# A hybrid block on one core: the order of work between the first FFN and the key searches

## The edit

On VectorE all four groups of rows are brought back and normalized before the first rotation; the fourth stood between the second and the third rotation. TensorE and ScalarE take the fourth group's transposes and deviations, the early logits and the early exponentials in an order to match. The third unit's logits, exponentials and key stand ahead of the gates and gated values on TensorE, ScalarE and GpSimd. The steps of batch two's rotation on GpSimd begin at step 3 of the loop and no longer at step 0. No operation is added, removed or resized.

```diff
-LATE_STEPS = 14
+LATE_STEPS, LATE_FROM = 14, 3
@@ the order of banks @@
         plan_rope(0, "dve")
+        bk.add(("xT", 2, 3), "act")
         plan_rope(1, "dve")
-        bk.add(("xT", 2, 3), "act")
+        plan_early_logits(0)
         plan_rope(2, "dve")
-        plan_early_logits(0)
         plan_early_logits(1)
         plan_rope(3, "dve")
+        plan_early_logits(2)
         for t in range(TILES):
             bk.add(("vg", t), "act", 3)
-        plan_early_logits(2)
@@ GpSimd @@
             third_part(0)
+            key(0)
             third_part(1)
-            key(0)
             third_part(2)
             key(1)
             third_part(3)
+            key(2)
             for t in range(TILES):
                 gated_value(t)
 ...
-                for n in share(range(len(LATE)), LATE_STEPS, j):
+                for n in share(range(len(LATE)), LATE_STEPS, j - LATE_FROM):
                     late_rope(n)
 ...
-                if j + AHEAD < NU:
+                if AHEAD0 <= j + AHEAD < NU:
                     key(j + AHEAD)
@@ ScalarE @@
             transposed(2, 1)
+            deviations(2, 2)
             indexer_rows(0)
             indexer_rows(1)
-            deviations(2, 2)
+            deviations(2, 3)
             transposed(2, 2)
+            transposed(2, 3)
             first_part(0)
             first_part(1)
             second_part(0)
-            deviations(2, 3)
-            transposed(2, 3)
+            early_expk(0)
             first_part(2)
             second_part(1)
-            early_expk(0)
             early_expk(1)
             first_part(3)
             second_part(2)
             second_part(3)
+            early_expk(2)
             for t in range(TILES):
                 gates(t)
             act.wait_ge(sg_ready, 3 * TILES)
             act.sem_inc(act_freed, 3)
-            early_expk(2)
@@ TensorE @@
             rope(0)
+            transposes(2, 3)
             rope(1)
-            transposes(2, 3)
+            early_logits(0)
             rope(2)
-            early_logits(0)
             early_logits(1)
             rope(3)
+            early_logits(2)
             for t in range(TILES):
                 k = bk.fill(pe, ("vg", t))
 ...
-            early_logits(2)
@@ VectorE @@
             ffn(0)
-            experts_back(0, 0)
-            experts_back(0, 1)
-            experts_back(0, 2)
+            for g in range(GROUPS):
+                experts_back(0, g)
 ...
             rest(0)
-            experts_back(0, 3)
             rotate(2)
```

## The program it belongs to

```python
x = x + attn_a(layernorm(x))     # linear attention, 16 heads of 64
x = x + ffn(layernorm(x))        # top-1 routing to 8 experts, 128 -> 512 -> 128
x = x + attn_b(layernorm(x))     # indexed sparse attention, below
x = x + ffn(layernorm(x))        # the same experts

# attn_b: 4 indexer heads choose 32 keys per query, 16 heads of 8 attend to them
match = sigmoid(q_I @ k_I.T + gate_bias)      # x sigmoids that do not change the order within a row
top_idx = top_k(where(causal, match, -inf), with the first 4 keys always in)
q, k = rotary(x @ W_q.T), rotary(x @ W_k.T)
v = (x @ W_v.T) * sigmoid(x @ W_gv.T)
o = softmax(q @ k.T / sqrt(8) + bias(top_idx)) @ v
out = (o * sigmoid(x @ W_go.T)) @ W_o.T
```

## The kernel as it stood

| | before |
|---|---|
| median of 3 runs | 897.98 us |
| profiled execution | 898.24 us, span 896.5 us |
| VectorE (DVE) busy | 651.1 us (73%) |
| TensorE (PE) busy | 667.8 us (74%) |
| ScalarE (ACT) busy | 485.5 us (54%) |
| GpSimd (POOL) busy | 405.1 us (45%) |

### Profiler output for the unedited kernel

The page is one execution under the profiler, slowest core; times in us unless marked ns, Lnnn a source line. Parts: engine busy times, 40 slices in busy tenths (PEclk is TensorE's granted clock), DMA queues, the critical chain, the costliest instruction groups (busy, mean ns, idle before and its releaser), DMA issues. The chain is left out here.

```text
span 896.5 us, 17660 instructions
## 1 busy us (share of the span) xinstructions
PE 667.8 (74%) x5739; PEld 379.9 (42%) x5818; DVE 651.1 (73%) x1926; ACT 485.5 (54%) x1020; POOL 405.1 (45%) x753
## 2 busy tenths in 40 slices
PE   5953397378698898898898898897898897634960
PEld 4752274133244344444444444443443455522740
DVE  4269222469699999999999999999999965691311
ACT  4327033148476676676676676676775774270320
POOL 4213300617888865545555455454554530052005
PEclk9955599689899899999999999999998999555995
DMA  8600211347100090020220200300400023002113
GB/s 247 243 0 19 80 39 33 97 113 178 31 2 2 12 242 1 22 57 1 44 34 2 64 14 2 75 3 2 77 1 2 1 91 99 1 25 84 30 35 91
DMA packets 45089, 49.21 MB, mean 55 GB/s; under 512 B 4500, under 2 KB 35076, under 8 KB 44868
## 3 DMA queue, kind: packets, MB, share of 16 engines
q1 hardware_dynamic: 42948, 43.85, 18.8%
q0 software_dynamic: 2048, 4.20, 1.5%
HBM read 25.78 MB, written 16.74 MB: 47 GB/s over the span
## 5 line engine op out<-in xcount | busy, mean ns | idle before, releaser
L1763 DVE MAX8 top<-W1s 128x8 f32<-128x1024 f32 (+7 forms) x256 | 194.4, 760 | 12.4 <-POOLq L772 3.7
L1074 ACT ACTIVATE W2s<-PS 128x512 f32<-128x512 f32 x288 | 169.1, 596 | 58.6 <-PE PS L1136 55.9
L1136 PE MATMUL PS<-arena 128*128 128x256 bf16 (+7 forms) x896 | 187.1, 290 | 10.7 <-issue 6.2
L1765 DVE MATCH_REPLACE8 W1s<-top,W1s 128x1024 f32<-128x1024 f32 (+7 forms) x256 | 190.1, 742 | 0.0
L1778 DVE CUSTOM_DVE_ANT_0 larger<-PS,GAIN 128x512 bf16<-128x512 f32 (+7 forms) x256 | 108.8, 448 | 25.5 <-PE PS L1136 20.0
L1136 PE MATMUL PS<-W2s,VA 128*9 128x128 f32 x2304 | 112.8, 279 | 12.3 <-ACT W2s L1074 11.2
L1082 ACT ACTIVATE GAIN<-PS 128x512 f32<-128x512 f32 (+4 forms) x176 | 91.4, 519 | 36.7 <-PE PS L1136 21.8
L1136 PEld LDWEIGHTS PS<-arena 128*128 128x128 bf16 (+1 forms) x896 | 89.1, 113 | 51.2 <-issue 8.4
L1136 PE MATMUL PS<-ident_b,BIAS 128*128 128x512 bf16 x210 | 82.9, 395 | 2.3 <-ACT W2s L1074 2.0
L687 POOL DMA_INDIRECT XN<-YS,pos x32 | 30.3, 947 | 119.8 <-DMA YS<-arena 110.7
L806 POOL CAST mh<-mx 128x4 bf16<-128x4 f32 x64 | 12.9, 201 | 139.4 <-DVE mx L1778 139.2
(11 more groups left out here) (194 smaller groups left out, 1177.8 us busy)
## 6 DMA issues: line engine op xcount, KB each, us to landing
arena<-stacks SPq DMA_DIRECT2D x32, 192.0 KB
W1s<-in_L_ffn_W_dram SPq DMA_DIRECT2D x2, 2048.0 KB, 8.9
big<-big SPq DMA_DIRECT2D x32, 128.0 KB, 2.4
stacks<-arena SPq DMA_DIRECT2D x8, 384.0 KB, 2.6
XS<-arena SPq DMA_DIRECT2D x1, 2112.0 KB, 18.7
stacks<-arena SPq DMA_DIRECT2D x8, 256.0 KB, 2.9
arena<-XS SPq DMA_DIRECT2D x14, 128.0 KB, 2.4
YS<-arena SPq DMA_DIRECT2D x14, 128.0 KB, 1.8
```

Source lines behind the costliest of these rows:

```text
L1074: act.activation(PROB[n % 4], PS[:, 4 + n % 2, :], ACT.Exp, scale=HD ** -0.5).then_inc(prob_ready, 1)
L1136: return pe.matmul(out_, lhsT, rhs, start=start, stop=stop, skip_group_check=True)
L1763: dve.max(top8[:, :], kv).then_inc(top_step, 1)
L1765: dve.match_replace(kv, top8[:, :], kv, TAKEN).then_inc(top_step, 1)
```

## On the chip

Change in run time: -1.4%.

The changed kernel takes 886.09 us (884.87 to 886.94, 4 runs) against 898.82 us before (the fourth run joined to the three of the table above): a ratio of 0.9864, 95% interval 0.9838 to 0.9889, so 12.7 us less. The profiled execution's span is 884.3 us (896.5 before).

The account below looks back on a forecast made before the run. VectorE, nearly full during the searches, was taken to bound the kernel; about 5 us from an earlier start plus 3.2 us from the third key, together 8 us, gave 890 us, range 884.5 to 896.5.

Parts of the forecast that it names:

- VectorE is full during the searches: VectorE from 300 to 700 us: busy 377.84 of 400 us, so an earlier start of the searches carries to the end.
- the earlier start: VectorE ahead of the first search: rotations finish 4 to 7 us earlier, counted as about 5 us in the total.
- The sum: Whole kernel: about 5 us from starting the searches earlier and 3.2 us from the third key, together 8 us.
- the order on TensorE: TensorE's queue: the third rotation stands behind the fourth group's late transposes, needs none of that group, and waits 2.91 us.
- VectorE would do the fourth group while it would wait 3.48 us: VectorE before the first rotation: fourth group's rows are done during the 3.48 us wait for the third group's deviations.
- the third key's wait: VectorE at the third search: 3.23 us wait vanishes with the key ahead of the gates and late rotation three steps later.
- the first row maximum would go on waiting: VectorE at the first row maximum: about 4 us stays, as TensorE finishes batch two's rotations and ScalarE empties them.
- The way to a slower kernel: Third key holds back ScalarE's gates, row maximum comes no earlier, late steps delay a key: about 903 us; slower 0.05.

## Looking back

### Why the prediction was right, and which term was too small

The main cause of the measured gain is rows first, that is, the four groups of rows brought back ahead of the first rotation, with the other engines' lists in an order to match. With it alone the kernel took 888.51 us against 897.69, 9.2 of the 12.7 us that the whole change brings (898.82 to 886.09; the two medians of the kernel before differ by 1.1 us). What it took away is above all a stand of TensorE: before, it idled 5.94 us for the fourth group's rows while the third rotation, which needed none of them, stood behind; after the change it idles 1.33 us there.

- The prediction said that VectorE is full during the searches and that an earlier start is therefore kept to the end. That held: the first search started 7.86 us earlier, the first row maximum 10.97 us, and the last step of the searches 12.79 us (750.20 to 737.41).
- It put the earlier start at about 5 us, 4 to 7. That term was mis-sized: it measured 7.86 us, and VectorE's idle time from the third group's rows to the first search fell from 10.95 to 2.68 us. The sum had looked at waits of 3.48 and 2.91 us and left out three further ones in the same stretch, 1.68 us ahead of the first rotation and 1.01 and 0.88 us at the third and fourth; they ended with the same change.
- It named the order on TensorE as a reason: the third rotation stood behind transposes that it did not need. With those transposes, and ScalarE's copy of them, moved behind the fourth rotation and nothing else, the kernel took 893.09 us against 898.49, and the stretch to the first search shrank by 5.7 of the 8.1 us; the waits of 2.91, 1.01 and 0.88 us were gone. The Trainium skill's page "PSUM — Partial Sum Buffer", section "Engine vs sequencer instructions", says that matmuls start and complete in program order; the trace of that run agrees, as the third rotation no longer waited when only the order was changed, 188.91 us instead of 192.39. Not foreseen was that TensorE ran slowly after its stand: its granted clock was 0.56 from 189.5 to 195.8 us before, and 1.00 from 181.6 to 189.7 us after the change. By the rows of the transposes and of the first pair of matmuls behind them (1.11 and 1.91 us before, 0.66 and 1.02 after), an estimated 1.3 of the 2.91 us were the slower clock.
- It said that VectorE would do the fourth group while it would wait 3.48 us for the third group's deviations. That step did not come about in this way: ScalarE now takes those deviations ahead of the indexer's rows, and the wait itself fell to 0.36 us. The fourth group's rows then filled the time until the first rotation, which started at 181.51 us (181.12 before) without its wait of 1.68 us. With only the transposes moved, ScalarE's deviations stayed where they were, and so did that wait (3.43 us). The changed kernel's further 2.4 us lie beyond what the transposes' move gave; how they divide between ScalarE's order and the fourth group no run shows.
- It put 3.2 us on the third key's wait, for the key's new place and the later rotation steps together. Together they do end it: from the first to the third search 3.13 us are saved. But the two are one remedy twice: with the key back behind the gates the kernel took 885.9 us, with the rotation steps back at the start of the loop 885.3 us, and with both back 888.51 us. In the kernel before, each alone brought 4.5 us (the later steps) and 2.8 us (the key). What held the key were the late rotation's steps ahead of it, which stood 4.78 us for their input.
- It said that the first row maximum would go on waiting for about 4 us, for TensorE's last rotation and ScalarE's emptying of it. It waited 4.03 us, and for these. That this is the size of the old wait, 4.00 us, is luck: the old one was for the first bias, for which TensorE stood 4.14 us. The last rotation ended at 217.9 us instead of 224.9, and the row maximum followed it by 3.1 us instead of 7.0. Not foreseen was that a table load of 1.28 us and the fourth unit's exponential now stand on ScalarE just ahead of what the row maximum needs; with the key back behind the gates that load came earlier, and the row maximum waited 3.29 us.
- Not in the sum were 1.8 us between the first row maximum and the end of the searches; 0.6 us were lost behind them. The 1.8 us go with the later rotation steps: this stretch took 515.7 to 516.5 us in the three traces of kernels with them and 517.1 to 518.4 us in the five without. That is one trace of each kernel, and no run tells why.
- The way to a slower kernel, gates held back by the third key, did not happen: ScalarE's gates did stand 2.35 us for GpSimd after four tiles (1.55 us before), but began at 199.30 us instead of 206.49.

### What to carry to other kernels

When an engine that is full for the rest of the program starts late, add up all of its idle time in the stretch ahead of that start, and not only the longest waits: one cause behind several of them (here a stand in TensorE's queue) may go at once. Look in each in-order queue for work that is ready but stands behind work that waits; moving the transposes behind the rotations was worth 5.4 us without touching an instruction. Where two moves serve the same wait, test each alone: here either was enough once the rows came first.

### What the runs showed of the hardware

TensorE's clock had not been in the forecast. Before, TensorE stood 4.14 us for the first bias, and then ran at half the clock: these are busy times of before, the idle stretch and the one behind it, and of after, the same kind of work (the granted clock is third from the end of the line).

```profile
226.30:230.40 4.10, 0.00 (x0) 0.13 (x2) 1.45 (x3) 0.47 (x1) 3.74 (x5) 0.86 0.43 78
230.40:235.90 5.50, 5.49 (x13) 1.96 (x13) 3.53 (x9) 1.79 (x3) 4.70 (x9) 0.50 0.00 0
```

```profile
219.10:223.50 4.40, 4.07 (x20) 1.24 (x16) 2.54 (x7) 3.43 (x6) 2.52 (x6) 1.00 0.08 15
```

One matmul of 512 columns in bf16 took 0.63 us in the first and 0.38 us in the second, that is at 1.2 and at 2.4 GHz. The Trainium skill's page "TensorE: Matmul & The Clock Gate", section "What's actually happening", gives these two levels, the lower one for an idle engine; the trace agrees, with 0.50 behind the stand of 4.14 us. The same was seen ahead of the third rotation: behind the stand of 5.94 us the granted clock was 0.56 for 6.3 us, the lower level for most of it, and in the kernel with only the third key moved it was 0.50 for 12.7 us, and that trace took 1.6 us more to the first search. In these places what waited for TensorE paid for its idling and then for the slower matmuls behind it.

A subtraction of VectorE with two inputs from SBUF stretched beside GpSimd's work: after the change one of 256 columns took 1.38 us, and another of the same size, on the same tile just ahead of it, 0.42 us.

```profile
192.18 0.42 DVE L1727 TENSOR_TENSOR dsum<-arena 128x256 f32<-128x256 f32 x1
...
193.12 1.38 DVE L1741 TENSOR_TENSOR dsum<-dsum,dparts 128x256 f32<-128x256 f32 x1
```

GpSimd was at work on its third parts from 192.65 us for 2.87 us (two instructions of usually 1.15 us each). With only the third key moved, a subtraction of the same line and size ran once while GpSimd stood idle (202.02 to 203.50 us) and once just behind the start of GpSimd's next instruction at 203.50:

```profile
202.68 0.42 DVE L1742 TENSOR_TENSOR dsum<-dsum,dparts 128x256 f32<-128x256 f32 x1
...
203.62 1.38 DVE L1742 TENSOR_TENSOR dsum<-dsum,dparts 128x256 f32<-128x256 f32 x1
```

The Trainium skill's page "SBUF — State Buffer", section "Who interferes with whom", says that such an operation contends with a GpSimd instruction that reads SBUF; the trace agrees, with 0.42 us alone and 1.38 us beside GpSimd.
